# Gates and attention scores moved from SBUF into PSUM in a fused graph-network kernel, with a new instruction order

**Profiler page.** The page is one execution under the profiler, slowest core; times in us unless marked ns, Lnnn a source line. Parts: engine busy times, 40 slices in busy tenths (PEclk is TensorE's granted clock), DMA queues, the critical chain, the costliest instruction groups (busy, mean ns, idle before and its releaser), DMA issues.

```text
span 158.4 us, 2933 instructions; the slowest of 8 cores (157.0 to 158.4 us)
## 1 busy us (share of the span) xinstructions
PE 141.0 (89%) x1034; PEld 132.3 (84%) x1034; DVE 122.0 (77%) x327; ACT 92.6 (58%) x229; POOL 71.7 (45%) x89
## 2 busy tenths in 40 slices
PE   7499998998999992998899989999988997999970
PEld 7398987897999991997899989999966985999950
DVE  0479899999998999887998998566586984485334
ACT  3457596785677856668877482534592683235220
POOL 1006059966751379945540150630089178254112
PEclk9959999999999999579999999999999999999999
DMA  4999500000000410000000000000000000000101
GB/s 134 236 276 243 225 0 4 0 4 0 0 0 1 48 23 2 0 0 4 0 2 0 4 2 0 0 4 0 0 0 0 2 4 0 0 4 0 66 0 66
DMA packets 3134, 5.36 MB, mean 34 GB/s; under 512 B 560, under 2 KB 1200, under 8 KB 3120
## 3 DMA queue, kind: packets, MB, share of 16 engines
q1 hardware_dynamic: 3120, 5.18, 12.0%
HBM read 4.66 MB, written 0.53 MB: 33 GB/s over the span
## 4 chain that ended last, share of the span: by engine, by line
PE 48%; DVE 34%; issue 5%; ACT 4%; DMA 3%; POOL 2%; SPq 1%; POOLq 0%; DVEq 0%; ACTq 0%
PE bank L577 6%; PE bank L578 6%; PE bank L584 6%; DVE hT L944 6%; DVE v_buf L939 4%; PE bank L551 4%; PE bank L561 4%; DMA At_f<-adjT 3%; PE bank L556 3%; DVE x_nat L983 3%; DVE gates L927 3%; PE bank L557 3%; DVE q_lo L907 3%; DVE kept L934 2%; PE bank L636 2%
## 5 line engine op out<-in xcount | busy, mean ns | idle before, releaser
L1077 POOL TENSOR_TENSOR rstd<-rstd,neg_half 128x2 f32<-128x2 f32 x16 | 12.2, 766 | 38.8 <-DVE rstd L978 38.6
L1073 POOL TENSOR_TENSOR t_lo<-hT,t_hi 128x256 fp32r<-128x256 f32 x16 | 13.1, 822 | 20.6 <-ACT t_hi L764 20.6
L577 PE MATMUL bank<-adjT_hi,n_hi 128*128 128x256 f32 x64 | 17.1, 289 | 0.0
L578 PE MATMUL bank<-adjT_lo,n_hi 128*128 128x256 f32 x64 | 16.9, 286 | 0.0
L551 PE MATMUL bank<-ident,hT 128*128 128x128 f32 x56 | 11.1, 286 | 4.3 <-DVE hT L944 4.0
L944 DVE SCALAR_TENSOR_TENSOR hT<-kept,v_buf 128x256 f32<-128x256 f32 x20 | 13.9, 702 | 1.0
L584 PE MATMUL bank<-adjT_hi,n_lo 128*128 128x256 f32 x64 | 13.4, 291 | 0.0
L907 DVE TENSOR_TENSOR n_lo<-bank,n_hi 128x256 fp32r<-128x256 f32 x24 | 9.9, 417 | 4.0 <-ACT n_hi L764 3.9
L927 DVE SCALAR_TENSOR_TENSOR gates<-gates,hT 128x256 f32<-128x256 f32 x20 | 12.0, 608 | 1.2 <-ACT gates L781 1.2
L561 PE MATMUL bank<-m_lo,w_hi 128*128 128x256 f32 x40 | 12.2, 315 | 0.8 <-DVE m_lo L907 0.8
L764 ACT ACTIVATE n_hi<-bank 128x256 fp32r<-128x256 f32 x24 | 9.0, 380 | 6.6 <-PE bank L667 5.4
(11 more groups left out here) (152 smaller groups left out, 506.8 us busy)
## 6 DMA issues: line engine op xcount, KB each, us to landing
At_f<-adjT SPq DMA_DIRECT2D x4, 256.0 KB, 5.4
A_f<-adj SPq DMA_DIRECT2D x1, 1024.0 KB, 12.0
late_raw<-late_w SPq DMA_DIRECT2D x1, 576.0 KB, 12.7
x_in<-x SPq DMA_DIRECT2D x2, 256.0 KB, 4.8
early_raw<-early_w SPq DMA_DIRECT2D x1, 512.0 KB, 7.9
xT_in<-xT SPq DMA_DIRECT2D x2, 256.0 KB, 8.3
out<-x_nat SPq DMA_DIRECT2D x4, 128.0 KB, 1.7
dinv_row<-dinv_scratch SPq DMA_DIRECT2D x1, 256.0 KB, 4.3
```

What stands on the lines that cost most here:

```text
L577: pe.matmul(b1, n_hi[k][:, c, :], mat_hi[:, c, own], start=start and c == 0, stop=False)
L578: pe.matmul(b1, n_hi[k][:, c, :], mat_lo[:, c, own], start=False, stop=False)
```

**Old kernel.**

- time, median of 3 runs: 160.51 us
- profiled execution: span of its slowest core: 158.4 us
- spans of the 8 cores: 157.0 to 158.4 us
- TensorE (PE) busy, 1034 matmuls: 141.0 us, 89%
- VectorE (DVE) busy, 327 instructions: 122.0 us, 77%
- ScalarE (ACT) busy, 229 instructions: 92.6 us, 58%
- GpSimd (POOL) busy, 89 instructions: 71.7 us, 45%
- chain that ended last, by engine: PE 48%, DVE 34%, issue 5%, ACT 4%, DMA 3%
- of it the lines of hT, v_buf and kept: 6%, 4% and 2%
- granted TensorE clock, mean of die 0 and die 1: 0.972 and 0.997

**Reference program.**

```python
def step(h, _):                                   # layer 0, five times
    m = einsum('nm,bmd->bnd', adj, h)
    av = concatenate([m, m], axis=-1)
    u3 = h @ u3_w.T + u3_b
    z = sigmoid(av @ w3_w.T + w3_b + u3)
    r = sigmoid(av @ w4_w.T + w4_b + u3)
    hv = tanh(av @ w5_w.T + w5_b + (r * h @ u5_w.T + u5_b))
    return (1.0 - z) * h + z * hv
...
# layer 1: relu of a polynomial in adj, applied to x, times Theta1, + bias
# layer 2: attention
A = tanh((x @ q) @ (x @ k).T / sqrt(128) / 8.0) * 8.0
A = exp(A) * adj
out = (A / A.sum(-1)) @ x @ v
# layer 3: Chebyshev polynomial of the scaled Laplacian of adj, applied to x
# after each layer: x = layernorm(x + layer(x))
```

**Modification.** The tanh of z is written in place into `bank0` of its unit instead of into SBUF. `kept` reads z from the bank; (z+1)v is written into the free upper half of the same bank, and the new state reads it from there. In the attention the tanh and the exp are applied in place in the bank, and the masking reads the bank and writes SBUF; the scores of the second block of keys therefore wait for the masking of the first instead of its tanh. r and (r+1)h stay in SBUF. The scheduler counts in whole nanoseconds with other durations, holds certain VectorE operations and all GpSimd operations apart in its model (`SHARES_PORT`), and orders the work by a table of planned starts instead of urgencies.

```diff
-    ("S scores", "pe", 2 * W, "bank0", "q_hi q_lo t_hi@{p} t_lo@{p} s_tanh"),
+    ("S scores", "pe", 2 * W, "bank0", "q_hi q_lo t_hi@{p} t_lo@{p} masked"),
...
+SHARES_PORT = {
+    "R rh", "R q_lo",
+    "X0 n_lo", "X0 t_lo", "norm var_eps", "norm normed", "adjT lo", "w sums", "w lo", "u lo", "biases", "positive",
+    "safe a", "safe b", "dinv", "negative",
 }
...
+PLAN = {
+    "A hi0": { 5: (23007, 22527, 26479, 28159), 9: (35823, 37015, 42159, 40847), 13: (58297, 55897, 51353, 50873),
+    17: (71604, 73876, 63700, 65140), }, "A hi1": { 5: (25279, 24559, 30671, 31151), 9: (37855, 39887, 42999, 43479),
+    13: (58777, 56497, 53033, 52553), 17: (72684, 75068, 64660, 65860), }, "A in0": { 1: (5730, 5490, 10984, 10744),
...
 def play(nodes, urgency, start):
...
+    port = {"dve": 0, "pool": 0}
     ready = {e: set() for e in ENGINES}
+    shares = {key for key, (e, _, _) in nodes.items() if e == "pool" or e == "dve" and name_of(key) in SHARES_PORT}
...
 
     def choice(e):
-        return min(((round(max(free[e], at[key]), 6), round(urgency[key], 6), e, str(key), key) for key in ready[e]),
-                   default=None)
+        other = port["pool" if e == "dve" else "dve"]
+        return min(((max(free[e], at[key], other if key in shares else 0), urgency[key], e, str(key), key)
+                    for key in ready[e]), default=None)
...
+            port[e] = free[e] - (DVE_FREES if e == "dve" else POOL_FREES)
+            changed |= {"dve", "pool"}
         for n in after[key]:
...
+def planned(nodes):
+    return {key: PLAN[name_of(key)][LIST[key[1]][1]][key[0]] if isinstance(key[0], int) else SHARED_PLAN[key[0]][key[1]]
+            for key in nodes}
+
...
-    begun = play(nodes, urgency, start)
+    begun = play(nodes, planned(nodes), start)
...
-        r_buf, z_buf = [g[:, 0, :] for g in gates], [g[:, 1, :] for g in gates]
+        r_buf = [g[:, 0, :] for g in gates]
...
-                        wait("s_tanh")
+                        wait("masked")
                     for c in range(HC):
...
                 if op == "U z_tanh":
                     wait("bank0")
-                    act.activation(z_buf[u][:], b0, ACT.Tanh, bias=bias[:, BZ:BZ + 1], scale=0.5)\
+                    act.activation(b0, b0, ACT.Tanh, bias=bias[:, BZ:BZ + 1], scale=0.5)\
                         .then_inc(sig["z_tanh"][u], 1)
...
                 if op == "S tanh":
                     wait("bank0")
-                    act.activation(e_buf[layer][u][:], pair, ACT.Tanh, scale=SCORE).then_inc(sig["s_tanh"][u], 1)
+                    act.activation(pair, pair, ACT.Tanh, scale=SCORE).then_inc(sig["s_tanh"][u], 1)
                 if op == "S exp":
                     wait("s_tanh")
-                    act.activation(e_buf[layer][u][:], e_buf[layer][u][:], ACT.Exp, scale=8.0)\
+                    act.activation(pair, pair, ACT.Exp, scale=8.0)\
                         .then_inc(sig["s_exp"][u], 1)
                 if op in ("XA m", "O m"):
...
+                taken_at = bank0[u][:, HN:N]
+                pair = bank0[u][:].rearrange("p (c n) -> p c n", c=HC)
...
                     wait("z_tanh")
-                    dve.scalar_tensor_tensor(kept[u][:], z_buf[u][:], 1.0, hT[u][:], ALU.subtract, ALU.mult)\
+                    dve.scalar_tensor_tensor(kept[u][:], b0, 1.0, hT[u][:], ALU.subtract, ALU.mult)\
                         .then_inc(sig["h_kept"][u], 1)
                 if op == "U v_taken":
                     wait("z_tanh")
                     wait("v_tanh")
-                    dve.scalar_tensor_tensor(v_buf[u][:], z_buf[u][:], 1.0, v_buf[u][:], ALU.add, ALU.mult)\
+                    dve.scalar_tensor_tensor(taken_at, b0, 1.0, v_buf[u][:], ALU.add, ALU.mult)\
                         .then_inc(sig["v_taken"][u], 1)
                 if op == "U h_new":
                     wait("h_kept")
                     wait("v_taken")
-                    dve.scalar_tensor_tensor(hT[u][:], kept[u][:], -0.5, v_buf[u][:], ALU.mult, ALU.add)\
+                    dve.scalar_tensor_tensor(hT[u][:], kept[u][:], -0.5, taken_at, ALU.mult, ALU.add)\
                         .then_inc(sig["h_new"][u], 1)
                 if op in ("T n_lo", "Y n_lo"):
...
                     low("q_lo", q_lo[u][:], b1, q_hi[u][:])
                 if op == "S masked":
                     wait("s_exp")
-                    dve.tensor_tensor(e_buf[layer][u][:], e_buf[layer][u][:],
+                    dve.tensor_tensor(e_buf[layer][u][:], pair,
                                       At_f[:, layer * HC:(layer + 1) * HC, own], ALU.mult)\
                         .then_inc(sig["masked"][u], 1)
```

More of the change, by code:

```diff
@@ L34 @@
 STAGES += [("XA", 3), ("Y", 3), ("Z", 3), ("ZT3", 3)]
-PASS, TURN = 0.109, 0.218
+PASS, TURN = 120, 232
 W = 3 * PASS
-FULL = 0.218
-COPY, BIASED, MOVE, PAIR, PAIR_MOVE = 0.264, 0.358, 0.307, 0.478, 0.520
-ELEM, PAIR_ELEM, POOLED = 0.335, 0.602, 0.687
+FULL = 224
+COPY, BIASED, MOVE, PAIR, PAIR_MOVE = 264, 358, 307, 478, 478
+ELEM, PAIR_ELEM, POOLED = 335, 600, 700
 NORM = [
     ("norm summed", "dve", ELEM, "norm_steps", "bank0"),
[L46 to L50, removed]
+    ("norm stats", "dve", 385, "norm_steps", "norm_steps"),
+    ("norm moments", "dve", 150, "norm_steps", "norm_steps"),
+    ("norm var_eps", "dve", 70, "norm_steps", "norm_steps"),
+    ("norm rstd", "pool", 670, "rstd", "norm_steps"),
+    ("norm normed", "dve", 512, "normed", "rstd"),
 ]
@@ L74 @@
     ("S e_sum", "pool", POOLED, "e_sum", "masked"),
-    ("S sum", "pe", 8 * PASS, "bank1", "normed@{p} masked"),
+    ("S sum", "pe", 864, "bank1", "normed@{p} masked"),
 ]
@@ L125 @@
           ("Y n_lo", "dve", ELEM, "n_lo", "n_hi")],
-    "Z": [("Z x", "pe", 4 * PASS, None, "t_copied m_copied"),
+    "Z": [("Z x", "pe", 432, None, "t_copied m_copied"),
           ("Z hi0", "pe", 4 * PASS, None, "=Z_x n_hi@0"),
@@ L133 @@
     "ZT3": [("Z turn", "pe", TURN, "bank0", "=Z_lo1@p hT_copied"),
-            ("norm stats", "dve", 0.404, "norm_steps", "bank0")] + NORM[2:],
+            ("norm stats", "dve", 385, "norm_steps", "bank0")] + NORM[2:],
     "G": [("G qk hi", "pe", 2 * PASS, None, "t_hi"),
@@ L140 @@
     "SL": BLOCK + [("S e_total", "pool", POOLED, "e_total", "e_sum")],
-    "O": [("O sums", "pe", 0.45, "bank0", "e_total"),
+    "O": [("O sums", "pe", 450, "bank0", "e_total"),
           ("O m", "act", COPY, "m_copied", "bank1"),
-          ("O recip", "dve", 0.10, "recip", "bank0")],
+          ("O recip", "dve", 100, "recip", "bank0")],
     "VT": [("V", "pe", 2 * FULL, "bank0", "=S_sum@p m_copied recip"),
-           ("norm summed", "dve", 0.526, "norm_steps", "bank0")] + NORM[1:] + NODES_SPLIT + X_TURNED,
+           ("norm summed", "dve", 526, "norm_steps", "bank0")] + NORM[1:] + NODES_SPLIT + X_TURNED,
@@ L146 @@
 }
 CHUNKS = range(4)
-ADJT_AT, EARLY_AT, BIASES_AT, QK_AT, LATE_AT = (4.1, 4.8, 5.5, 6.3), 8.4, 10.0, 10.6, 18.0
-ARRIVES = {"X0 n_hi": (3.3, 7.0), "X0 t_hi": (9.2, 9.9), "X0 hT": (9.1, 9.8)}
+ADJT_AT, EARLY_AT, BIASES_AT, QK_AT, LATE_AT = (4700, 6900, 7700, 8300), 11400, 12200, 12400, 19500
+ARRIVES = {"X0 n_hi": (3700, 9700), "X0 t_hi": (12300, 12700), "X0 hT": (12300, 12700)}
 SHARED = {}
 for c in CHUNKS:
-    SHARED["adjT hi", c] = ("act", 0.52, [], ADJT_AT[c])
-    SHARED["adjT lo", c] = ("dve", 0.60, [("adjT hi", c)], 0.0)
@@ L156 @@
[L156 to L164, removed]
-for c in CHUNKS:
[L166 to L178, removed]
@@ L179 @@
-for c in CHUNKS:
[L180 to L184, removed]
+    SHARED["adjT hi", c] = ("act", 520, [], ADJT_AT[c])
+    SHARED["adjT lo", c] = ("dve", 600, [("adjT hi", c)], 0)
+SHARED["w sums", 0] = ("dve", 750, [], EARLY_AT)
@@ new lines @@
+SHARED["w hi", 0] = ("act", 413, [("w sums", 0)], 0)
+SHARED["w lo", 0] = ("dve", 470, [("w hi", 0)], 0)
+SHARED["u hi", 0] = ("act", 400, [], EARLY_AT)
+SHARED["u lo", 0] = ("dve", 400, [("u hi", 0)], 0)
+SHARED["biases", 0] = ("dve", 400, [], BIASES_AT)
+SHARED["qk", 0] = ("pe", 430, [], QK_AT)
+SHARED["qk hi", 0] = ("act", 160, [("qk", 0)], 0)
+SHARED["qk lo", 0] = ("dve", 250, [("qk hi", 0)], 0)
+for c in CHUNKS:
+    SHARED["adj hi", c] = ("act", 520, [], LATE_AT)
+    SHARED["adj lo", c] = ("pool", 1420, [("adj hi", c)], 0)
+    SHARED["diagonal", c] = ("pool", 660, [("adj lo", c)], 0)
+    SHARED["degree", c] = ("dve", 600, [("diagonal", c)], 0)
@@ new lines @@
+SHARED["weights a", 0] = ("pool", 2400, [], LATE_AT)
+SHARED["weights b", 0] = ("pool", 1500, [("weights a", 0)], 0)
+SHARED["positive", 0] = ("dve", 100, [("degree", c) for c in CHUNKS], 0)
+SHARED["safe a", 0] = ("dve", 150, [("positive", 0)], 0)
+SHARED["safe b", 0] = ("dve", 100, [("safe a", 0)], 0)
+SHARED["pow", 0] = ("pool", 1000, [("safe b", 0)], 0)
+SHARED["dinv", 0] = ("dve", 100, [("pow", 0)], 0)
+SHARED["dinv row", 0] = ("dma", 5500, [("dinv", 0)], 0)
+SHARED["negative", 0] = ("dve", 100, [("dinv", 0)], 0)
@@ L187 @@
+for c in CHUNKS:
+    SHARED["lap rows", c] = ("pool", 1550, [("dinv row", 0)], 0)
```

(76 more changed lines are left out.)

**Forecast.** VectorE was taken to set the pace through the five gated steps, TensorE behind them. Of 12.0 us leaving VectorE, 10 us were counted from the steps and next to nothing from attention, giving 150.5 us, range 146 to 155.5.

**Effect.** Run time went down by 6.6%.

| | before | after |
|---|---|---|
| time, median | 160.51 us | 149.96 us |
| ratio of the times, 95% interval | | 0.9339 (0.9296 to 0.9381) |
| profiled execution: its own time, span of its slowest core | not kept, 158.4 us | 150.52, 148.8 us |
| VectorE busy, TensorE busy | 122.0, 141.0 us | 107.6, 135.6 us |

One of the five runs of the kernel after took 160.9 us, with the granted clock of one die at 0.82 to 0.84, and the ratios here and the medians of the experiments leave out such slow runs (without it the median of the kernel after is 149.92 us).

The account below looks back on a forecast made before the run.

Parts of the forecast that it names:

- The three updates (kept, (z+1)v and hT) shrink from 36.9 to 24.9 us: Gated steps, VectorE: 60 operations reading a bank at about 415 ns each, so 12.0 us leave VectorE.
- Why they shrink: Gated steps: averages of 622, 540 and 702 ns with SBUF operands, set against 412 ns for a subtraction reading a bank.
- Ten microseconds come from the steps by the placement: Five gated steps: 10 us gained, from 6.3 us by the chain and queueing up to 12.0, some lost to TensorE.
- the lower bound: Gated steps: the three lines hold 19 us of the chain; a third off is 6.3 us, the least gain.
- The order is only a risk: Whole kernel: the fixed new order got no gain, only a possible cost that makes engines wait in turn.
- The attention's longer wait is covered by other units: Attention: second-block scores wait for the masking instead of the tanh, covered by other units; gain next to nothing.
- The way to the other side, dear writes into banks: ScalarE or VectorE bank writes, or the new order, cost over 12 us: about 163 us; slower given 0.06.

**Why the time came out as forecast, and where the prediction was wrong.**

The main cause of the measured outcome is the gates' move, which frees three VectorE updates from waits for GpSimd. With z and (z+1)v in the banks alone, under the old order, the kernel took 154.23 us, ratio 0.9606 (0.9565 to 0.9648), which is by the ratio 6.3 of the 10.5 us. The rest came when the new order was added to it: with the gates in the banks and the new order, the attention still in SBUF, 150.75 us, ratio 0.9414 (0.9321 to 0.9507), 3.1 us more by the two ratios; the last 1.2 us, by the attention's placement, are not set apart by their intervals. That 150.5 us lay so near the measured 149.96 is in part luck: a term that was too large, the placement's, and one put at nothing, the order's, made up for each other.

**The three updates (kept, (z+1)v and hT) shrink from 36.9 to 24.9 us: right.** The trace of after has 25.0 us. The price, taken from another operation with a bank operand (412 ns), held: 415, 416 and 425 ns.

**Why they shrink: left open by the prediction, and shown since.** It set averages with SBUF operands against one with a bank operand, as if the operand's place were the price. The medians of `hT` are 426 ns in SBUF and 420 ns with the bank; the average of 702 ns came from single ones of up to 1.56 us. The long ones are waits for GpSimd: in the kernel before 20 of the 60 updates took over 480 ns, and each ended 0.27 to 0.29 us behind the end of a GpSimd operation. With the bank operand 27 of the 60 began while a GpSimd operation ran, and none took over 433 ns. With every tile in SBUF and GpSimd's larger operations cut to an eighth, the same three took 457, 447 and 447 ns, and the kernel 147.87 us in one run (it left out part of those tiles). The Trainium skill, "GPSIMD Engine Reference", section 8 (Key points), says that GpSimd shares its SBUF interfaces with VectorE and contends with VectorE instructions that have two SBUF inputs. The trace agrees: the `hT` that started 0.41 us into a 1.69 us GpSimd operation ended 0.28 us behind it.

**Ten microseconds come from the steps by the placement: the mis-sized term.** The prediction let nearly all of VectorE's 12 us become time, 6.3 by the chain's shares and the rest as queueing. The gates alone, with the order unchanged, gave 6.3 us, no more than the chain's share: these three lines held 12% of the chain before, 19 us, and a third of that, the lower bound, is what came off. TensorE was not yet the limit: with GpSimd's operations cut short, under the old order, the steps ended at 84.9 us, against 91.5 us with the gates' move alone. Part of the waits for GpSimd is still there after the gates' move: (r+1)h and its low part, with two SBUF operands, take 617 and 571 ns on average, and 437 and 435 ns with GpSimd's operations cut short.

**The order is only a risk: wrong, it gave the rest.** The prediction gave the new order no gain. By itself it has none (160.83 us, ratio 1.0003, 0.996 to 1.0046): with the updates still in SBUF, TensorE waits 4.9 us for `hT`, and the steps end at 101.9 instead of 97.1 us. On top of the gates' placement it is worth about 3.1 us: it brings matmuls forward, so that 650 instead of 628 are done when the steps end (91.3 and 91.5 us in the traces with and without the new order), and what follows the steps takes 57.7 instead of 61.2 us. At 0.12 us each (six in a row on the chain before took 0.72 us) the 22 matmuls are 2.6 us, an estimate.

**The attention's longer wait is covered by other units: wrong under the old order, right under the new.** With the attention alone moved under the old scheduler the kernel took 165.87 us, ratio 1.0353 (1.0327 to 1.0379). The attention lasted 29.3 instead of 23.8 us: the scheduler had answered the longer wait by letting other units' last layer pass ahead (197 matmuls in that stretch instead of 145). With both placements under that scheduler, 5.5 of the 7.9 us won in the steps were lost again, and the kernel took 158.27 us. So the forecast's 150.5 us hold only for the placement and the order together. Under the new order the attention lasts 21.7 us, and 22.9 us with its tanh and exp back in SBUF.

**The way to the other side, dear writes into banks: did not come.** In the kernel after ScalarE's tanh of z took 445 ns into the bank against 469 ns into SBUF before, and VectorE's (z+1)v 425 ns.

What stays open: which instructions of the new order bring the 3 us, why the placement alone won no more than 6.3 us, and whether the attention's 1.2 us stand in the time of the whole kernel.

**What to carry to other kernels.**

Where VectorE sets the pace beside a busy GpSimd, compare the median with the mean of its operations: if only the mean is long, look whether the long ones end just behind GpSimd operations. Here they did, and one operand in a bank took the wait away (25.0 instead of 36.9 us for the three updates, with no dearer write); shorter GpSimd work did so too. Do not count all the freed time as gain: here 6.3 of 12 us came by themselves, as much as the chain's share of these lines gave, and a new order of the work brought 3.1 more. And a wait that is lengthened in a planned order is priced by what the planner then does, not by the wait: here 5.7 us with one edge changed.

**What the runs showed of the hardware.**

- A VectorE operation with both tensor operands in SBUF (`hT`, 128x256) takes 426 ns in the median and up to 1.56 us beside GpSimd; a held one ended 0.27 to 0.29 us behind the end of the GpSimd operation. With one operand in a bank none of the 60 updates took over 433 ns, though 27 began while a GpSimd operation ran.
- It is not only the operations with two tensors: the last step of the layer norm, with one SBUF tensor, averaged 503 ns before and 396 ns after, with no change to its operands but a new place in the order (505 ns with the gates alone moved, 413 ns with the order alone). In the trace of the kernel before 15 of the 24 took 334 to 346 ns, and the other nine, 746 to 852 ns, each ended 0.08 us behind the end of a GpSimd operation; so these were waits for GpSimd too.
- For the two-tensor operations a bank source does not cost more than an SBUF source here (415 to 425 ns against a median of 426). The table in the Trainium skill, "VectorE: DVE Perf Modes", section "The TRN2 errata", puts a VectorE operation from PSUM at 120 cycles plus its elements and one from SBUF at 58, a difference of 62 cycles; the trace does not agree for these two-tensor operations. For the layer norm's last step, with one tensor, the bank is the dearer source: 380 to 410 ns against 334 to 346 ns.
- ScalarE's exp of 128x512 in place in a bank: 586 ns, against 623 and 629 ns in SBUF. Its tanh from a bank: 582 ns into the bank, 586 and 594 ns into SBUF.
